# Transposes of the identity into an unread bank while TensorE waits

## The diff under test

A helper issues n transposes of the 128x128 identity into columns 0 to 127 of a bank. It is called with 32 of them after the identity is ready and 10 after the first batch's transposes (bank 5), with 8 behind the column sums of each round, and with 40 behind the transposes of the gates (bank 6). Nothing reads what they write, and the calls set no semaphore and wait for none.

```diff
+        def turn_over(bank, n):
+
+            for _ in range(n):
+                pe_.transpose(banks[bank][:, 0:P], ident[:, :], ident[:, :])
...
                         last = pe_.matmul(banks[0][:, 0:B * E], ones[:, :], gate_e[:, t, :, :], start=t == 0,
                                           stop=t == NT - 1)
                     last.then_inc(e_col_ps, 1)
+                    turn_over(6, 8)
 
                 column_sums(0)
                 with pe.Fori(1, SINKHORN) as i:
...
                 for t in range(NT):
                     last = pe_.transpose(banks[2][0:B * E, P * t:P * t + P], gate_e[:, t, :, :], ident[:, :])
                 last.then_inc(e_gT_ps, 1)
+                turn_over(6, 40)
                 pe.wait_ge(e_picks, 1)
...
             pe.wait_ge(ident_ready, 1)
+            turn_over(5, 32)
             transposes_x(0)
+            turn_over(5, 10)
             pe.wait_ge(wk_in, 16)
```

## What the kernel has to compute

```python
# x: (8, 256, 256) float32, ctx_1024: (8, 256, 256) float32
x = x + tanh(g_xattn[0]) * L0_xattn(ctx_1024, layernorm(x), mask, ...)   # 8 heads of 64, keys from ctx and x
x = x + tanh(g_ffn[0]) * L0_ffn(layernorm(x), ...)                       # attention, 4 chosen heads of 16
x = x + tanh(g_xattn[1]) * L1_xattn(layernorm(x), ctx_1024, ...)         # linear attention
x = x + tanh(g_ffn[1]) * L1_ffn(layernorm(x), gate_w, experts)
return x

def L1_ffn(x, gate_w, experts):                  # 8 experts, M = 32 tokens for each
    gates = einsum('bnd,de->bne', x, gate_w)
    t = log(clip(gates, 1e-6))
    for _ in range(8):                           # the gate normalization
        t = t - logsumexp(t, axis=-2, keepdims=True)
        t = t - logsumexp(t, axis=-1, keepdims=True)
    vals, idx = top_k(swapaxes(exp(t), -1, -2), M)
    # the chosen tokens through their expert, times the gate value, put back at their places
```

## Where the time went without the edit

| what | value |
|---|---|
| time of the kernel, median of 3 | 754.24 us |
| the profiled execution: its own time, its span | 754.36 us, 752.6 us |
| PE busy, share of the span | 681.0 us, 90% |
| mean granted clock of TensorE | 0.947 |
| share of the chain that ended last: PE, DVE, POOL | 77%, 14%, 3% |
| chain: L1838 (projections) | 18% |
| chain: L1279, L1305, L1292 (gather, scatter, experts) | 2% each |

### One profiled run, no edit

How to read it: one execution, slowest core, us unless ns; L and a number is a source line. 1 busy time by engine, 2 the same in 40 slices (tenths; PEclk the granted TensorE clock), 3 DMA queues, 4 the chain that set the end, 5 groups by cost and what they waited for, 6 DMA issues and landing times.

```text
span 752.6 us, 11731 instructions
## 1 busy us (share of the span) xinstructions
PE 681.0 (90%) x3696; PEld 422.1 (56%) x3696; DVE 482.2 (64%) x1318; ACT 362.3 (48%) x946; POOL 351.6 (47%) x608
## 2 busy tenths in 40 slices
PE   2989999999999999999998899999899997752798
PEld 1435555555555555555554667777565555641575
DVE  3455567576675666755748656766459998747931
ACT  1355646555656455565665355455576673100121
POOL 4645467465473674643735455664345564200000
PEclk9999999999999999999999999999999998555699
DMA  8920000000000000000000000003000000000012
GB/s 274 280 79 1 0 1 1 2 0 1 2 1 1 0 1 2 1 1 2 0 1 1 1 2 1 2 1 113 0 1 1 1 1 1 0 0 0 1 43 71
DMA packets 17835, 16.81 MB, mean 22 GB/s; under 512 B 4080, under 2 KB 16880, under 8 KB 17776
## 3 DMA queue, kind: packets, MB, share of 16 engines
q1 hardware_dynamic: 16768, 15.55, 6.5%
q10 hardware_dynamic: 1008, 0.53, 0.3%
HBM read 13.99 MB, written 2.10 MB: 21 GB/s over the span
## 4 chain that ended last, share of the span: by engine, by line
PE 77%; DVE 14%; POOL 3%; issue 3%; ACT 2%; DMA 1%; SPq 0%; POOLq 0%; DVEq 0%; ACTq 0%
PE bank L1838 18%; PE bank L1899 8%; PE bank L1925 8%; PE bank L1907 7%; PE bank L1934 4%; PE bank L983 4%; PE bank L1886 3%; PE bank L1009 2%; PE bank L1279 2%; PE bank L1305 2%; PE bank L1292 2%; PE bank L1034 2%; PE bank L994 2%; PE bank L1020 2%; PE bank L1043 2%
## 5 line engine op out<-in xcount | busy, mean ns | idle before, releaser
L1838 PE MATMUL bank<-arena 128*128 128x512 f32 x256 | 125.5, 615 | 2.5 <-ACT arena L1690 1.3
L1421 POOL TENSOR_TENSOR rnorm<-sumsq,half 128x8 f32<-128x8 f32 x48 | 79.9, 1665 | 4.0
L1426 POOL TENSOR_SCALAR probs<-probs,recip_a 128x512 f32<-128x512 f32 x64 | 44.7, 706 | 68.3 <-DVE recip_a L1565 66.9
L1838 PEld LDWEIGHTS bank<-arena 128*128 128x128 f32 x256 | 44.7, 194 | 53.9 <-issue 46.8
L1899 PE MATMUL bank<-arena 64*128 64x512 f32 x256 | 72.3, 641 | 1.9 <-ACT arena L1706 1.0
L1426 POOL TENSOR_SCALAR scores<-scores,recip_a 128x512 f32<-128x512 f32 x64 | 43.9, 693 | 63.1 <-DVE recip_a L1565 61.0
L1724 ACT ACTIVATE probs<-probs,negmax 128x512 f32<-128x512 f32 x64 | 45.8, 721 | 54.4 <-DVE negmax L1558 54.4
L1724 ACT ACTIVATE scores<-scores,negmax 128x512 f32<-128x512 f32 x64 | 45.7, 715 | 54.1 <-DVE negmax L1558 54.1
L1925 PE MATMUL bank<-probsT,arena 128*64 128x256 f32 x512 | 63.7, 392 | 1.8 <-ACT hT_all L1714 1.1
L1558 DVE CUSTOM_DVE_ANT_0 scores<-bank,mask_row 128x512 f32<-128x512 f32 x64 | 41.5, 685 | 31.5 <-PE bank L1899 19.1
L1570 DVE COPY probsT<-bank 128x512 f32<-128x512 f32 x64 | 43.9, 686 | 20.3 <-PE bank L1907 19.0
(11 more groups left out here) (214 smaller groups left out, 1456.6 us busy)
## 6 DMA issues: line engine op xcount, KB each, us to landing
head_tab<-in_head_weights SPq DMA_DIRECT2D x1, 3072.0 KB
head_tab<-in_L_ffn_experts SPq DMA_DIRECT2D x1, 2048.0 KB, 8.6
out<-x_all SPq DMA_DIRECT2D x8, 256.0 KB, 2.1
c_all<-in_ctx SPq DMA_DIRECT2D x3, 512.0 KB, 12.6
x_all<-in_x SPq DMA_DIRECT2D x3, 512.0 KB, 11.9
arena<-in_L_xattn_Wkv SPq DMA_DIRECT2D x2, 512.0 KB, 6.6
c_all<-in_ctx SPq DMA_DIRECT2D x2, 256.0 KB, 5.3
x_all<-in_x SPq DMA_DIRECT2D x2, 256.0 KB, 6.2
```

The lines of the kernel that those rows point to most:

```text
L1421: pool_.tensor_tensor(rnorm[:, i, :], sumsq[:, i, :], half[:, 0:HA], ALU.pow).then_inc(a_rn, 1)
L1426: pool_.tensor_scalar(tile, tile, recip_a[:, at:at + 1], 1.0, ALU.mult, ALU.mult).then_inc(a_sc, 1)
L1838: last = pe_.matmul(banks[bank][:, :], xT_a[:, k, P * t:P * t + P], w[:, k, :], start=k == 0, stop=k == ND - 1)
```

## Timing with the edit

Change in run time: -0.30%.

The kernel with the change takes 751.20 us (median of 22 runs, 747.19 to 753.18), the kernel before 753.89 us beside it (22 runs, 749.79 to 754.90): ratio 0.9970, 95% interval 0.9957 to 0.9982, so 2.7 us faster. The profiled execution took 751.95 us, with a span of 750.2 us and a mean granted clock of 0.951. Executions of either kernel lie several us apart, those of the kernel before in two groups near 749.5 and 754 us (2 of these 22 in the lower one), so that a pair of single traces is not yet a comparison.

The account below looks back on a forecast made before the run. TensorE, waiting or at half speed, was taken to be on the path that sets the end. All terms made 9 us; with mainly start and rounds paying, 754.2 less 5.5 gave 748.7 us, 8 in 10 between 744.5 and 754.3.

Parts of the forecast that it names:

- The start pays: At the kernel's start: transposes in TensorE's wait bring the first projections and first transposes to full speed, saving 2.5 us.
- The rounds save half a us each: Gate normalization: column sums shrink by 0.5 us a round once the clock rises after two or three rounds, 2.5 to 3 us.
- Little behind the 40 transposes: Before and in the first gather: possible savings of 1.0 and 2.8 us, expected to pay little because the clock may fall.
- The other side: Start, rounds and gates: transposes don't lift the clock and overrun the waits, 757 us; slower by over 0.2% had chance 0.09.

## Looking back

### Why the prediction was right in sign and too large

The forecast was 748.7 us, 5.5 us faster; the kernel came out 2.7 us faster.

**The start pays: right.** TensorE's first wait, for the first batch, was filled with 32 transposes of the identity. The forecast said that TensorE reaches the first projections at full speed and saves 2.5 us. This is the main cause of the measured outcome. With the start's transposes alone the kernel took 751.03 us against 753.80 (ratio 0.9965, interval 0.9944 to 0.9986), in the mean 2.9 of the 3.9 us that the whole change took off on the same chip; the 1.0 us between them is inside their noise. From the first transpose of the batch to its first key transpose it is 13.21 us with them in five traces and 15.13 to 16.42 us without in six. The 32 took 5.42 us, less than the 7.7 us that 0.24 us each would make, so the clock rose among them, and it was still up when the first batch came 2.12 us behind them: its eight transposes took 1.09 us instead of 1.94. How soon it rose differs by execution: the same 32 took from 5.21 to 6.59 us in five traces. The Trainium skill, TensorE: Matmul & The Clock Gate, section "What's actually happening", says that the hardware looks at TensorE's activity in windows that run freely and are not set back when a kernel starts; the trace agrees, with that spread.

**The rounds save half a us each: the step that failed.** In each of the eight rounds of the gate normalization TensorE makes the column sums and then waits for VectorE. The forecast took it that eight transposes in each round's wait lift the clock after two or three rounds, for 2.5 to 3 us. They fitted into the wait, with 0.20 us to spare, and moved nothing: the clock stayed at 0.50 through all eight rounds, with TensorE busy for 4.6 to 4.8 us of every 5, and the column sums of a round took 1.12 us as before. The gate's transposes alone gave 753.72 us against 753.80 (ratio 1.0010, interval 0.9995 to 1.0025), and five traces with them take 84.7 to 85.2 us from the start of the first column sum to the start of the last scatter matmul, against 84.6 to 85.2 in four without. With ten transposes in a round in place of eight, which closes the gap, the clock was up after two rounds, a round took 2.57 us instead of 3.03, and that stretch 82.0 us. So transposes can lift the clock there, and eight a round fell short; whether by their number or by the gap they left stays open, as ten change both. The busy time in the profile did not show it. Without this term the forecast would have been 2.5 to 3 us.

**Little behind the 40 transposes: right.** The 40 stand behind the transposes of the gates, ahead of the wait for VectorE's picks. The forecast expected that the clock may fall again in the wait behind them. They took 5.09 us, half the time that the slow pace would need, ended 3.69 us before the matmuls that spread the picks, and those and the first gather of tokens stayed slow: the granted clock, 1.00 at 690 to 692 us, was 0.50 again at 696 to 698 us, and the gather took 5.77 us, within the 5.62 to 6.28 us of the traces without these transposes. With 70 transposes there and 28 more ahead of the gather, the gather's two halves took 1.99 us each, and the stretch from the first column sum to the last scatter 82.4 us. The Trainium skill, TensorE: Matmul & The Clock Gate, section "HAM oscillation — how this bites in real kernels", tells of a kernel in which each wait between two bursts of matmuls sends the clock back down, so that each burst begins slow; the trace agrees, with 5.77 us for a gather that takes 3.98 where the waits are filled.

**The other side was not met.** The forecast's way to a slower kernel was that transposes don't lift the clock at all and overrun the waits, 757 us. They did lift it at the start and behind the rounds, and none overran.

**What the forecast left out.** It read one trace of the kernel before as the kernel. Its executions vary by 5 to 7 us within a set, and the shorter ones show the higher mean granted clock (0.951 to 0.954 under 751 us, 0.947 or 0.948 over 753 us). So the measured gain depends on the runs beside it. The whole change gave a ratio of 0.9970 in the first comparison, and 0.9947 and 0.9950 in two later ones. Beside a set with 19 of 35 executions of the kernel before under 751 us, the start's transposes alone gave a ratio of 0.9997, and beside a set with 2 of 29 there 0.9965, while their own median hardly moved (750.65 and 751.03 us). The first of these, taken alone, would have said that the start brings nothing; as the two sets ran on two chips, the chip's part in it was not separated. In the first pair of traces a lead of 3.3 us at 624 us also shrank to 1.3 us at 640 us, at 24 matmuls that ran at half the clock; a second trace of the kernel before shows the same 4.92 us there, and two later traces of the whole change 2.58 and 2.92 us, so it is not the change's doing.

### What to carry to other kernels

Filling a wait of TensorE paid here where real work followed the fill after 0.8 to 2.5 us and TensorE's order set the end. A fill that stopped 3.2 to 3.7 us early, or one of eight transposes in each round of a loop where ten lifted the clock, was as good as none. Look at the granted clock and at the time of one repeated matmul behind the fill, not at the busy share. Where the clock's steps fall differently in each execution, compare the time of one stretch over several traces of both kernels before believing a difference of a few us.

### What was not expected of the hardware

- TensorE was busy for 4.6 to 4.8 us of every 5 through the rounds, and its clock stayed at 0.50, the lower of its two levels (1.2 GHz), for all of them; with ten transposes a round it rose to 1.00 (2.4 GHz) after two rounds and then held, with 0.81 us of waiting in each.
- Before the change the granted clock reads 1.00 also from 15 to 20 us, where five 512-column matmuls take 3.90 us, 0.78 us each, against 0.45 us each in the 5 us behind them: there the duration of a known matmul tells the speed, and the row of the clock does not.
- A wait of 2.27 us ahead of the key transposes near 54 us was followed by sixteen matmuls in 3.44 us in one execution (the kernel before) and in 1.95 us in another (the gate's transposes alone), with the same instructions ahead of them.
